# Four depthwise-separable convolutions: norm's scale in the write-out, and ScalarE's relus and sums in another order

## The edit

The norm's scale is no longer multiplied into the 1x1 weights; it is the `scale` operand of the activation that writes out. The spreading matmuls, the twelve VectorE multiplications and their semaphores go. `small` is loaded first and alone (SyncE's loads of x wait for it), and `pw_bn` is loaded behind the first strip's input, on the same queue. ScalarE begins each slot's sum right behind that slot's relu; its relus of strip 1 stand behind the z copies of strip 0, and those of a later strip behind the write-outs two strips ahead of it. VectorE's relu of strip 1 comes one slot later. The scratch for dynamic DMAs is set to 1024 bytes instead of 8192.

```diff
--- before.py
+++ after.py
@@ -77,8 +77,6 @@
         scale = sb("scale", [PARTITIONS, PAIRS])
 
         work = z[:, 3, 0, 0:8 * PAIRS].rearrange("p (n k) -> p n k", n=8)
-        spread = z[:, 3, 1, 0:PAIRS * GROUP].rearrange("p (k o) -> p k o", k=PAIRS)
-        ones = z[:, 3, 2, 0:PARTITIONS]
 
         ps = [ctx.enter_context(nc.psum_tensor(f"ps{i}", [PARTITIONS, BANDS, 512], F32)) for i in range(2)]
         ident = small[:, IDENT_AT:IDENT_AT + GROUP]
@@ -89,11 +87,7 @@
         x_loaded = [[sem(f"x_loaded{n}_{g}") for g in range(GROUPS)] for n in range(STRIPS)]
         setup = sem("setup")
         setup_sqrt = sem("setup_sqrt")
-        ones_ready = sem("ones_ready")
-        spread_ready = sem("spread_ready")
-        scale_spread = sem("scale_spread")
-        weights_ready = sem("weights_ready")
-        bias_ready = sem("bias_ready")
+        norm_ready = sem("norm_ready")
         borders_ready = sem("borders_ready")
         diag_ready = sem("diag_ready")
         relu_by_vector = sem("relu_by_vector")
@@ -205,8 +199,10 @@
         @block.sync
         def _(sp):
             slot, rows = relu_rows(0)
+            sp.wait_ge(small_loaded, 16)
             for g in range(GROUPS):
                 sp.dma_start(flat_rows(g, slot, rows), x[:, g, 0:rows * PITCH]).then_inc(first_loaded[g], 16)
+            sp.dma_start(pw_bn[:, :, :, :], pw_in).then_inc(pw_loaded, 16)
             for n in range(1, STRIPS):
                 slot, rows = relu_rows(n)
                 for g in range(GROUPS):
@@ -254,8 +250,6 @@
 
         @block.gpsimd
         def _(pool):
-            nc.gpsimd.memset(ones[:, :], 1.0).then_inc(ones_ready, 1)
-
             def diagonals(l, g):
                 n = TAPS_AT + (l * GROUPS + g) * TAPS + TAPS - OWN
                 nc.gpsimd.tensor_tensor(diag[:, g, :, :], ident.unsqueeze(1).broadcast_to([PARTITIONS, OWN, GROUP]),
@@ -376,6 +370,8 @@
                 return z[part, (GROUPS * t + slot) % Z_SLOTS, HOME[slot].index((k, b)), :]
 
             def pointwise(m, t, o):
+                if t == 0 and o == 0:
+                    pe.wait_ge(pw_loaded, 16)
                 pe.wait_ge(z_ready, GROUPS * (t + 1))
                 bank_free(m)
                 for k in range(GROUPS):
@@ -388,17 +384,7 @@
                                                     z_of(t, k, part, b), start=(k == 0), stop=(k == GROUPS - 1))
                 last.then_inc(pw_done, 1)
 
-            pe.wait_ge(ones_ready, 1)
-            pe.wait_ge(spread_ready, 1)
-            nc.tensor.matmul(ps[1][:, 0, 0:PAIRS * GROUP], ones[0:GROUP, :],
-                             spread[0:GROUP, :, :].rearrange("p k o -> p (k o)"), start=True, stop=True)
-            nc.tensor.matmul(ps[0][:, 0, 0:LAYERS * GROUP], ones[GROUP:2 * GROUP, :],
-                             spread[GROUP:2 * GROUP, 0:PAIRS:GROUPS, :], start=True, stop=True
-                             ).then_inc(scale_spread, 1)
-
             for m, (kind, t, g) in enumerate(PHASES):
-                if m == 1:
-                    pe.wait_ge(weights_ready, 1)
                 if kind == "dw":
                     depthwise(m, t, g)
                 else:
@@ -407,21 +393,19 @@
         @block.scalar
         def _(act):
             act.dma_start(small[:, :], small_in).then_inc(small_loaded, 16)
-            act.dma_start(pw_bn[:, :, :, :], pw_in).then_inc(pw_loaded, 16)
             act.wait_ge(setup, 1)
             nc.scalar.activation(work[:, 1, :], work[:, 0, :], ACT.Sqrt).then_inc(setup_sqrt, 1)
 
-            def relu_input(n):
-                if n >= STRIPS:
+            def relu_input(n, g):
+                if n >= STRIPS or g not in SCALAR_RELU:
                     return
                 slot, rows = relu_rows(n)
-                for g in SCALAR_RELU:
-                    if n == 0:
-                        act.wait_ge(first_loaded[g], 16)
-                    else:
-                        act.wait_ge(x_loaded[n][g], 16)
-                    nc.scalar.activation(flat_rows(g, slot, rows), flat_rows(g, slot, rows), ACT.Relu
-                                         ).then_inc(relu_by_scalar, 1)
+                if n == 0:
+                    act.wait_ge(first_loaded[g], 16)
+                else:
+                    act.wait_ge(x_loaded[n][g], 16)
+                nc.scalar.activation(flat_rows(g, slot, rows), flat_rows(g, slot, rows), ACT.Relu
+                                     ).then_inc(relu_by_scalar, 1)
 
             def begin_zv(t, g):
 
@@ -449,27 +433,31 @@
 
                     act.wait_ge(far_copied, 16 * GROUPS * l)
                 if t == 0 and o == 0:
-                    act.wait_ge(bias_ready, 1)
+                    act.wait_ge(norm_ready, 2)
                 first = slot_out(l, ROWS * n)
                 rows = img[:, o, 0:SLOTS * PITCH].rearrange("p (r w) -> p r w", w=PITCH)
                 nc.scalar.activation(
                     rows[:, first:first + ROWS, 1:1 + W].rearrange("p (r b) w -> p b r w", b=SUBS),
                     ps[m % 2][:, :, 0:BLK].rearrange("p b (r w) -> p b r w", w=W),
                     ACT.Identity if l == LAST else ACT.Relu,
-                    bias=bias[:, l * GROUPS + o:l * GROUPS + o + 1]).then_inc(out_written, 1)
-
-            relu_input(0)
+                    bias=bias[:, l * GROUPS + o:l * GROUPS + o + 1],
+                    scale=scale[:, l * GROUPS + o:l * GROUPS + o + 1]).then_inc(out_written, 1)
+
             for g in range(GROUPS):
+                relu_input(0, g)
                 begin_zv(0, g)
             for m, (kind, t, g) in enumerate(PHASES):
                 if kind == "dw":
-                    if layer(t) == 0 and g == 0:
-                        relu_input(strip(t) + 1)
                     copy_z(m, t, g)
+                    if t == 0:
+                        relu_input(1, g)
                     if not ends_layer(t):
                         begin_zv(t + 1, g)
                 else:
                     write_out(m, t, g)
+
+                    if layer(t) == 0:
+                        relu_input(strip(t) + 2, g)
                     if ends_layer(t) and t + 1 < TASKS:
                         begin_zv(t + 1, g)
 
@@ -491,23 +479,11 @@
             link(nc.vector.tensor_tensor(work[:, 4, :], work[:, 1, :], work[:, 3, :], ALU.add))
             link(nc.vector.tensor_scalar(work[:, 5, :], work[:, 4, :], 0.5, None, ALU.mult))
             link(nc.vector.reciprocal(work[:, 6, :], work[:, 5, :]))
-            link(nc.vector.tensor_tensor(scale[:, :], columns(GAMMA), work[:, 6, :], ALU.mult))
-            nc.vector.tensor_tensor(spread[:, :, :], ident.unsqueeze(1).broadcast_to([PARTITIONS, PAIRS, GROUP]),
-                                    scale[:, :].unsqueeze(2).broadcast_to([PARTITIONS, PAIRS, GROUP]),
-                                    ALU.mult).then_inc(spread_ready, 1)
+            nc.vector.tensor_tensor(scale[:, :], columns(GAMMA), work[:, 6, :], ALU.mult).then_inc(norm_ready, 1)
             link(nc.vector.tensor_tensor(work[:, 2, :], columns(PW_BIAS), columns(MEAN), ALU.subtract))
+            dve.wait_ge(norm_ready, 1)
             link(nc.vector.tensor_tensor(work[:, 3, :], work[:, 2, :], scale[:, :], ALU.mult))
-            nc.vector.tensor_tensor(bias[:, :], work[:, 3, :], columns(BETA), ALU.add).then_inc(bias_ready, 1)
-            dve.wait_ge(scale_spread, 1)
-            dve.wait_ge(pw_loaded, 16)
-            for l in range(LAYERS):
-                for o in range(GROUPS):
-                    n = (l * GROUPS + o) * GROUP
-                    row = ps[0][:, 0, l * GROUP:(l + 1) * GROUP] if o == 1 else ps[1][:, 0, n:n + GROUP]
-                    columns_of = pw_bn[:, l, :, o * GROUP:(o + 1) * GROUP]
-                    last = nc.vector.tensor_tensor(columns_of, columns_of, row.unsqueeze(1).broadcast_to(
-                        [PARTITIONS, GROUPS, GROUP]), ALU.mult)
-            last.then_inc(weights_ready, 1)
+            nc.vector.tensor_tensor(bias[:, :], work[:, 3, :], columns(BETA), ALU.add).then_inc(norm_ready, 1)
 
             def relu_input(n):
                 if n >= STRIPS:
@@ -574,7 +550,7 @@
                 for g in range(GROUPS):
                     for k in range(len(SUMMED_FIRST)):
                         sum_tap(t0, g, k)
-                    if g == 0 and l == 0:
+                    if g == 1 and l == 0:
                         relu_input(1)
                 slots = [(t, g) for t in range(t0 + 1, t0 + STRIPS) for g in range(GROUPS)]
                 sum_tap(*slots[0], 0)
@@ -626,7 +602,7 @@
     pw = np.ascontiguousarray(np.tile(pw, (BANDS, 1, 1, 1)))
     shared = {"small_dram": small, "pw_dram": pw}
 
-    nc = bacc.Bacc("TRN2", target_bir_lowering=False, num_devices=CORES, dynamic_dma_scratch_size=8192)
+    nc = bacc.Bacc("TRN2", target_bir_lowering=False, num_devices=CORES, dynamic_dma_scratch_size=1024)
     dram = lambda name, a: nc.dram_tensor(name, a.shape, F32, kind="ExternalInput").ap()
     x_ap = dram("x_dram", x[0])
```

## The program it belongs to

```python
y = relu(x)
y = conv_general_dilated(y, dw_kernel, (1, 1), 'SAME', feature_group_count=96)   # 3x3 depthwise
y = y + dw_bias
y = conv_general_dilated(y, pw_kernel, (1, 1), 'SAME')                           # 1x1, 96 -> 96
y = y + pw_bias
inv = gamma * rsqrt(moving_var + 0.001)
y = y * inv + (beta - moving_mean * inv)
```

## Baseline

| what | value |
|---|---|
| time, median of 3 | 725.25 us (724.13 to 757.58) |
| the profiled execution | 727.54 us, its span 725.8 us (core 5; cores 719.4 to 725.8) |
| granted TensorE clock | 0.995 on core 5, 0.995 to 0.999 on the eight |
| TensorE busy | 684.6 us, 94% |
| VectorE busy | 598.7 us, 82% |
| ScalarE busy | 459.2 us, 63% |
| VectorE tap L535, mean of one | 2.08 us (288 of them) |
| ScalarE: begin L432, z copy L442, write-out L455, mean of one | 1.87, 1.66, 1.76 us (84 of each) |
| VectorE relu L523, of a 10-row and of an 8-row strip | 1.32, 1.09 us |
| ScalarE relu L423, of a 10-row strip; mean of all 14 | 2.08; 1.75 us |
| TensorE busy in 0 to 26 us, 26 to 175, 200 to 525 | 8.6 of 26, 140.2 of 149, 323.3 of 325 us |

### One profiled run, no edit

The page is one execution under the profiler, slowest core; times in us unless marked ns, Lnnn a source line. Parts: engine busy times, 40 slices in busy tenths (PEclk is TensorE's granted clock), DMA queues, the critical chain, the costliest instruction groups (busy, mean ns, idle before and its releaser), DMA issues.

```text
span 725.8 us, 40560 instructions; the slowest of 8 cores (719.4 to 725.8 us)
## 1 busy us (share of the span) xinstructions
PE 684.6 (94%) x19732; PEld 392.2 (54%) x19732; DVE 598.7 (82%) x327; ACT 459.2 (63%) x268; POOL 13.4 (2%) x23
## 2 busy tenths in 40 slices
PE   0889999999999999999999999999999999999995
PEld 0345545455555566555655665566654645565563
DVE  3797988899478899999748899999928979989870
ACT  1866686786376666766465676666656566576643
POOL 1000000001000000000100000000100000000000
PEclk9999999999999999999999999999999999999998
DMA  8542243220000000000000000000000123321333
GB/s 256 184 150 76 83 156 105 85 89 4 4 18 4 18 4 5 4 4 4 4 16 6 18 4 4 5 4 4 5 3 18 62 98 156 156 85 76 156 157 154
DMA packets 8513, 44.23 MB, mean 61 GB/s; under 512 B 992, under 2 KB 2848, under 8 KB 7968
## 3 DMA queue, kind: packets, MB, share of 16 engines
q1 hardware_dynamic: 8064, 40.95, 15.8%
q10 hardware_dynamic: 288, 0.70, 0.3%
HBM read 20.74 MB, written 19.35 MB: 55 GB/s over the span
## 4 chain that ended last, share of the span: by engine, by line
PE 89%; DMA 5%; ACT 3%; issue 2%; DVE 1%; SPq 0%; ACTq 0%; DVEq 0%
PE ps L309 45%; PE ps L386 31%; PE ps L318 11%; DMA img<-x_dram 5%; ACT z L442 1%; PE ps L313 1%; ACT zv L432 1%; ACT img L455 1%; DVE zv L535 1%; ACT img L423 0%; SPq L209 0%; ACTq L447 0%; ACTq L452 0%; ACTq L431 0%; DVEq L545 0%
## 5 line engine op out<-in xcount | busy, mean ns | idle before, releaser
L535 DVE SCALAR_TENSOR_TENSOR zv<-img,small,zv 128x1792 f32<-128x1792 f32 (+1 forms) x288 | 582.6, 2076 | 79.0 <-ACT zv L432 76.5
L309 PE MATMUL ps<-img,diag 32*32 32x448 f32 (+1 forms) x8688 | 380.1, 544 | 5.5 <-DVE img L523 4.2
L386 PE MATMUL ps<-z,pw_bn 32*32 32x448 f32 x8064 | 265.8, 547 | 14.2 <-ACT z L442 11.6
L309 PEld LDWEIGHTS ps<-img,diag 32*32 32x32 f32 (+1 forms) x8688 | 162.2, 114 | 192.6 <-issue 166.1
L442 ACT ACTIVATE z<-ps 128x1792 f32<-128x1792 f32 x84 | 139.8, 1664 | 175.7 <-PE ps L318 103.6
L386 PEld LDWEIGHTS ps<-z,pw_bn 32*32 32x32 f32 x8064 | 172.4, 103 | 89.9 <-issue 22.0
L455 ACT ACTIVATE img<-ps,bias 128x1792 f32<-128x1792 f32 x84 | 147.4, 1758 | 65.0 <-PE ps L386 64.8
L432 ACT ACTIVATE zv<-img,small 128x1792 f32<-128x1792 f32 x84 | 157.2, 1874 | 0.3
L318 PE MATMUL ps<-zv,small 32*32 32x448 f32 x2688 | 141.3, 543 | 2.5 <-DVE zv L535 1.7
L318 PEld LDWEIGHTS ps<-zv,small 32*32 32x32 f32 x2688 | 63.3, 103 | 28.8 <-issue 14.5
L423 ACT ACTIVATE img<-img 128x1800 f32<-128x1800 f32 (+1 forms) x14 | 24.4, 1753 | 13.5 <-DMA img<-x_dram 13.5
(11 more groups left out here) (25 smaller groups left out, 11.3 us busy)
## 6 DMA issues: line engine op xcount, KB each, us to landing
out_dram<-img SPq DMA_DIRECT2D x21, 900.0 KB, 5.3
img<-x_dram SPq DMA_DIRECT2D x18, 900.0 KB, 5.8
img<-x_dram SPq DMA_DIRECT2D x3, 1125.0 KB, 13.8
pw_bn<-pw_dram ACTq DMA_DIRECT2D x1, 576.0 KB, 14.0
halo<-img SPq DMA_DIRECT2D x3, 112.0 KB, 2.3
img<-img SPq DMA_DIRECT2D x3, 112.0 KB, 2.0
halo<-img SPq DMA_DIRECT2D x3, 84.0 KB, 3.3
img<-img SPq DMA_DIRECT2D x3, 84.0 KB, 2.1
```

What stands on the lines that cost most here:

```text
L309: return nc.tensor.matmul(to, weights, row_pair(part, l, g, row, dx), start=start, stop=stop)
L386: last = nc.tensor.matmul(ps[m % 2][q * GROUP:(q + 1) * GROUP, s, 0:BLK], pw_bn[part, layer(t), k, og * GROUP:(og + 1) * GROUP], z_of(t, k ...
L535: nc.vector.scalar_tensor_tensor(out=to, in0=src, scalar=tap_weight(layer(t), g, tap), in1=to, op0=ALU.mult, op1=ALU.add).then_inc(sem, 1)
```

## Expected

The prediction took TensorE to bound the kernel away from its ends, so gains came from its idle time: 8 us at the start plus 4 in layer 0, 12 us in sum, giving 713 us, range 708 to 719.

## On the chip

New time over old: 1.0239, so slower.

The changed kernel took 740.88 us (median of 4 runs, 739.16 to 742.26) beside 724.69 us for the kernel before: a ratio of 1.0239, with an interval of 1.0202 to 1.0276. The forecast was 713 us. The ratio takes in launches in which cores ran at a lower granted clock, since the changed kernel had no others here.

A forecast was written before the change was run, and what follows sets the result against it.

The forecast's parts named there:

- nothing of its work changes: TensorE, away from the kernel's ends: busy 684.6 of 725.8 us, work unchanged except two small spreading matmuls; gain only from idle time.
- The strongest rival named: Write-out's scale and later relus push ScalarE into the z copies: 1 to 2 us a strip, about 727 us; no own chance.
- The start: Kernel start: TensorE begins near 11.1 us, first merge at 17.2, 10 us earlier; 8 left after about 2 us waiting for VectorE.
- Layer 0: TensorE waits in layer 0, 4.6 us for ScalarE's z copies and 1.9 for issue: only 4 us counted as gain.
- The scale operand should cost nothing: ScalarE's write-out: scale as an operand should cost nothing, since the begin already takes one.

## Afterwards

### Why the prediction was wrong

**What failed.** The prediction took TensorE's own work as fixed ("nothing of its work changes"), summed only its idle time, and so put the clock at nothing. That step failed. The granted clock fell to 0.81 on four or six of the eight cores in every launch, in the trace from 77 us to about 236 us, and a 1x1 matmul went from 544 to 635 ns meanwhile. A fallen core (one with a mean clock near 0.956 in the launch) took 736.2 us on average and the others 713.6, so a fall cost 22.6 us, and the metric is the slowest core. In a second session the changed kernel fell in only one of six launches, and the five others took 717.7 us (median); 717.7 + 22.6 = 740.3 us, and 740.88 was measured. This is the main cause of the outcome.

The Trainium skill tells of such a level in "TensorE: Matmul & The Clock Gate", section "Seeing it yourself": a peak-current limiter that grants 13/16 of the clock, 0.8125. The trace agrees with the level (0.81). By the Trainium skill it takes the whole die and holds while the load lasts. Here it came by pairs of cores (in one launch of a third session cores 2 and 3 alone), and the clock was back at 1.00 at 238 us with TensorE busy for all of 230 to 242 us; the measurement decides. That current was the reason, no run here shows.

**Which part of the change.** ScalarE's new order, with VectorE's relu of strip 1 that goes with it, at least where the other parts are present. With TensorE's start put back late, but the new order kept, the kernel took 741.18 us and fell in 8 of 8 launches; with the old order put back, and the early start, the scaled write-out and the small scratch kept, 726.66 us and 2 of 12, beside 5 of 17 for the kernel before on the same chip. The changed kernel itself fell in 5 of 5 and 11 of 11 launches in two sessions, but in 1 of 6 in another, with a ratio of 0.9881. So the order makes the fall the rule on some chips or at some moments, and not on others. The very kernel with the late start fell in 8 of 8 launches in one session and in 2 of 9 in another, and the records of both bear the same chip number, so the moment may count as well as the chip.

**What stays open.** Why this order does it. TensorE's busy time in 26 to 75 us was 45.2 to 47.3 us on the cores of the kernel before and 45.4 to 46.7 on those of the changed one, so the idea that TensorE's work is denser ahead of the fall isn't borne out by busy time. Whether it is the per-slot start of the sums or the relus behind the write-outs wasn't tried apart, the new order was not tried alone on the kernel before, and how the cores' work lies against one another in time the traces don't show.

**The strongest rival named** was that ScalarE would be pushed into the z copies and give the gain back, for 727 us. That the time would end over 2% slower was given 0.03, too little, but by this mechanism it did not. TensorE's waits for z copies in 40 to 185 us were 0.9 to 4.6 us on the eight cores before and none to 1.8 us in the second session's trace of the changed kernel. Its slowest core has none left; these are all its waits in that stretch (us in total, times, longest):

```profile
PE ps L382 <- issue: 3.9, 4, 1.4
PE ps L303 <- issue: 0.5, 1, 0.5
```

**The start: right up to the first merge, its worth too large.** The parameters were to land at 3.2 us and landed at 2.75; the first relu was to run at 9.7 and ran at 9.77; TensorE was to start at 11.1 and started at 11.16. The first merge was put at 17.2 and came at 18.67 (18.16 in the second session), as TensorE was still busy with its own taps. Before it had come at 27.28, so 9.1 us were gained by that point in the second session. But of these, 8 were to last, and at the first merge of strip 1 (40.85 us instead of 45.91) it was 5.1. The three slots of strip 0 took 22.7 us from merge to merge instead of 18.6: the forecast had booked 2 us for this stretch, and it took 4.1. Timeline of the slowest core in the second session, and last the first merge of strip 1 in the kernel before:

```profile
18.16 0.53 PE L312 MATMUL ps<-zv,small 32*32 32x448 f32 x1
...
23.50 2.97 PE L303 MATMUL ps<-img,diag 32*64 32x448 f32 x65 [0.60 <-issue]
...
30.08 4.47 PE L303 MATMUL ps<-img,diag 32*64 32x448 f32 x97 [0.93 <-issue]
...
36.01 0.94 PE L312 MATMUL ps<-zv,small 32*32 32x448 f32 x5 [0.48 <-issue]
...
40.85 0.53 PE L312 MATMUL ps<-zv,small 32*32 32x448 f32 x1
```

```profile
45.91 0.53 PE L318 MATMUL ps<-zv,small 32*32 32x448 f32 x1
```

The mechanism was another, too. The forecast had TensorE wait for VectorE, which would wait 2 us for strip 1's input. VectorE waited 0.85 us there, and TensorE did not wait for VectorE at the first merge of strip 1; it lost the time within its own taps. Part of it are the gaps of 0.60, 0.93 and 0.48 us with no releaser, the first two of them while the loads keep the DMA engines full (share 0.99 to 1.00 from 10 to 30 us). The loss goes with running this stretch so early: with TensorE's start put back late, the same three slots took 17.9 to 20.6 us on the eight cores, in the second session's trace 21.3 to 24.6 us, and in the kernel before 17.4 to 19.7 us. What holds TensorE up there stays open.

**Layer 0: right in size, but not by the waits alone.** On the slowest core TensorE had waited 7.5 us in 40 to 185 us (4.6 for z copies, 2.9 else), and 4 were to be won. It waited 4.4 us afterwards, so 3.1 were won. Over all eight cores the mean of these waits went only from 5.8 to 4.5 us. The kernel before had also lost clock on its slowest core: after its wait of 2.16 us, which ended at 52.49, the windows show 0.70 and 0.50 (third number from the right), where the other cores show 1.00.

```profile
52.00:54.00 2.00, 1.51 (x35) 0.88 (x39) 2.00 (x2) 2.00 (x2) 0.00 (x0) 0.70 0.04 8
54.00:56.00 2.00, 2.00 (x51) 1.24 (x41) 1.97 (x2) 1.77 (x2) 0.00 (x0) 0.50 0.00 0
```

Counted from the first merge of strip 1 to the end, the slowest core took 679.9 us before and 676.4 after, 3.5 less, and the mean of the eight cores also shrank by 3.5. 5.1 + 3.5 = 8.6 us is what lies between the two traces (spans of 725.8 and 717.2 us), where 12 were forecast. The time of 717.7 us lies inside the forecast's 708 to 719, near its upper end.

**"The scale operand should cost nothing": wrong by 0.09 us a write-out.** It went from 1758 to 1849 ns, 7.6 us of ScalarE over 84 write-outs. The Trainium skill has it in "ScalarE: Activation LUTs", section "What ACT_TABLE_LOAD costs": each per-partition pointer operand adds about 93 ns. The trace agrees, with 91. The write-out had one such operand and has two now; the begin, taken as the model for "free", had two all along. It did not show in TensorE's waits for the z copies: they were 11.6 us over the whole kernel before and 7.0 after, on the slowest cores.

**The parts need one another.** The loads and the norm let TensorE start early, but without the new order they win nothing: with the scale moved alone the kernel took 727.66 us (ratio 1.0029), and with all but the orders changed 727.82 us (1.0032). TensorE starts at 15.19 or 11.99 us, waits 5.2 or 6.35 us for the first merge, and works on at a clock of 0.50 for some 5 us. The first merge came at 27.36 and 26.50 us in these, and near 18 us (17.0 to 19.4 on the eight cores of the second session's trace) where ScalarE begins each slot's sum at once. And putting TensorE's start back late costs just 2.8 us: 721.58 us, against 718.74 us in the same session for the changed kernel with the scratch at 8192 bytes, a difference that did nothing to the kernel before (ratio 1.0013).

### What to carry to other kernels

In a kernel on all eight cores, a sum of saved idle time holds only while the granted clock does. Look at the clock of every core in every launch before you explain a time, and compare cores whose clock fell with the others of the same launch; a single session can show +2.4% where another shows -1.2% for the same code. Before you credit a change with what the slowest core shows, look at all eight: the waits in layer 0 shrank by 3.1 us on one core and by 1.3 us on average. An earlier start of the engine that sets the time is worth only what the engines behind it in the chain let it keep: find what the first merge waits for, and move that first.

### What the runs showed of the hardware

- The clock falls in pairs of cores (0-1, 2-3, 4-5, 6-7), to 0.81 in the traces. In the traced falls it lasted about 159 us (77 to 236 us in two traces, 52 to between 210 and 215 in another). In the first of these TensorE was busy in all of 230 to 242 us, in which the clock came back. In launches of 800 us and more a pair had a mean of 0.81 to 0.85, so there it lasted for most of the kernel. The kernel before had falls too: in 17 of the 66 launches whose cores are listed.
- After an idle stretch of 5.2 to 6.4 us TensorE came back at 0.50 of its clock (1.2 of 2.4 GHz). A shorter one can do it too: in the kernel before, core 5 waited 2.16 us and was at 0.50 in 54 to 56 us, and core 7 of the changed kernel in its second session waited 2.34 us and was at 0.73 in 75 to 80 us. After its waits of up to 1.4 us in 40 to 185 us the slowest core of that launch stayed at 1.00.
- A second per-partition operand of an activation costs 91 ns.
